# The last half tile of a gated block: maximum over two and two chunks, evictions exchanged between ScalarE and VectorE, down, output and store by two column halves

**Profiler page.** The page is one execution under the profiler, slowest core; times in us unless marked ns, Lnnn a source line. Parts: engine busy times, 40 slices in busy tenths (PEclk is TensorE's granted clock), DMA queues, the critical chain, the costliest instruction groups (busy, mean ns, idle before and its releaser), DMA issues.

```text
span 604.5 us, 18405 instructions
## 1 busy us (share of the span) xinstructions
PE 579.7 (96%) x6584; PEld 340.3 (56%) x6584; DVE 529.8 (88%) x1152; ACT 449.5 (74%) x922; POOL 125.8 (21%) x284
## 2 busy tenths in 40 slices
PE   8997779999999999999999999999999999999996
PEld 4744445656565565656565565656565565656452
DVE  3899998998989898998989898998989899897964
ACT  4789779687786868687786868687686868687662
POOL 3255052120121212020121212031121212021100
PEclk9999879999999999999999999999999999999999
DMA  8958132050504114060503205050502305030000
GB/s 304 383 199 300 46 122 72 21 193 2 195 17 142 67 38 171 3 206 0 192 17 120 90 23 186 0 209 0 188 21 91 118 18 192 3 106 1 20 36 35
DMA packets 44113, 62.68 MB, mean 104 GB/s; under 512 B 1848, under 2 KB 25648, under 8 KB 44080
## 3 DMA queue, kind: packets, MB, share of 16 engines
q1 hardware_dynamic: 44080, 62.24, 29.3%
HBM read 53.72 MB, written 8.51 MB: 103 GB/s over the span
## 4 chain that ended last, share of the span: by engine, by line
PE 77%; DVE 8%; ACT 6%; issue 5%; POOL 2%; DMA 1%; DVEq 0%; SPq 0%; ACTq 0%; POOLq 0%
PE yb L1230 16%; PE gb L1204 16%; PE ub L1204 16%; PE tp L1251 8%; PE ab L1238 7%; PE ab L1218 4%; PE tp L1278 3%; PE ab L1261 2%; PE ab L1239 2%; POOL stage L446 2%; DVE stage L806 1%; PE ab L1312 1%; ACT wgT L535 1%; ACT wdT L535 1%; DMA xs<-in_x 1%
## 5 line engine op out<-in xcount | busy, mean ns | idle before, releaser
L1204 PE MATMUL gb<-wgT,xqT 128*128 128x512 bf16 x512 | 133.5, 384 | 0.1
L1204 PE MATMUL ub<-wuT,xqT 128*128 128x512 bf16 x512 | 132.8, 382 | 0.6 <-DVE stage L806 0.5
L1230 PE MATMUL yb<-wdT,stage 128*128 128x512 bf16 x512 | 120.6, 380 | 1.8 <-ACT stage L557 1.8
L543 ACT ACTIVATE relu<-gb 128x512 f32<-128x512 f32 x128 | 75.1, 587 | 45.9 <-PE gb L1204 45.6
L806 DVE TENSOR_TENSOR stage<-relu,ub 128x512 f32<-128x512 f32 x128 | 86.8, 678 | 15.4 <-ACT relu L545 14.5
L1204 PEld LDWEIGHTS ub<-wuT,xqT 128*128 128x128 bf16 x512 | 49.7, 99 | 64.0 <-DVE stage L806 5.4
L545 ACT ACTIVATE relu<-relu 128x512 f32<-128x512 f32 x128 | 80.8, 631 | 4.1
L933 DVE SCALAR_TENSOR_TENSOR dmat<-ab,dmat 128x384 f32<-128x384 f32 x128 | 65.0, 548 | 19.0 <-POOL dmat L454 13.5
L1230 PEld LDWEIGHTS yb<-wdT,stage 128*128 128x128 bf16 x512 | 47.1, 98 | 49.9 <-ACT stage L557 1.1
L1204 PEld LDWEIGHTS gb<-wgT,xqT 128*128 128x128 bf16 x512 | 46.1, 101 | 45.1 <-issue 1.3
L454 POOL TENSOR_SCALAR_AFFINE_SELECT dmat<-dmat 128x256 f32<-128x256 f32 x128 | 55.4, 461 | 62.9 <-ACT dmat L603 50.4
(11 more groups left out here) (131 smaller groups left out, 896.4 us busy)
## 6 DMA issues: line engine op xcount, KB each, us to landing
dmat<-max_rows SPq DMA_DIRECT2D x15, 1024.0 KB, 5.0
values<-in_ctx_v SPq DMA_DIRECT2D x16, 520.0 KB, 7.6
xs<-in_x SPq DMA_DIRECT2D x16, 512.0 KB, 5.8
cT<-in_ctx_t SPq DMA_DIRECT2D x16, 512.0 KB, 6.9
out<-stage SPq DMA_DIRECT2D x32, 256.0 KB, 2.0
stage<-in_w_gate SPq DMA_DIRECT2D x4, 1024.0 KB, 12.8
stage<-in_w_up SPq DMA_DIRECT2D x4, 1024.0 KB, 13.8
stage<-in_w_down SPq DMA_DIRECT2D x4, 1024.0 KB, 7.1
```

The costliest lines, as they stand in the source:

```text
L543: nc.scalar.activation(relu[:, c % 2, :], gb[c % 2][:, :], ACT.Relu).then_inc(g_free, 1)
L1204: last = nc.tensor.matmul(bank[c % 2][:, :], xqT[par][:, t, d, :], w[:, d, c * CH:(c + 1) * CH], start=(d == 0), stop=(d == KD - 1))
L1230: done = nc.tensor.matmul(yb[:, :], hqT[:, c, :], wdT[:, c, :], start=(c == 0), stop=(c == KF - 1))
```

**Old kernel.**

| what | value |
|---|---|
| time, median of 3 runs | 606.54 us (606.44 to 607.38) |
| the profiled execution: its own time, its span | 606.26 us, 604.5 us |
| TensorE / VectorE / ScalarE busy | 96% / 88% / 74% of the span |
| VectorE busy from 588.0 to 590.5 us | 1.41 of 2.50 us |
| TensorE busy from 590.5 to 594.4 us | 3.87 of 3.90 us |
| TensorE busy from 594.4 to 597.6 us | 1.07 of 3.20 us |
| TensorE busy from 597.6 to 601.2 us | 3.60 of 3.60 us |
| TensorE busy from 601.2 us to the end of the span | 0.01 of 3.30 us |
| granted clock of TensorE in each of these stretches | 1.00 of full speed |
| store of an output tile | 256 KB, 2.0 us from issue to landing (median) |

**Computes.**

```python
def act_quant(x):
    scale = 127.0 / jnp.clip(jnp.max(jnp.abs(x), axis=-1, keepdims=True), EPS, None)
    return jnp.clip(jnp.round(x * scale), -128.0, 127.0) / scale
def bitlinear(x, w):
    return act_quant(x) @ weight_quant(w).T
...
x = x + jnp.tanh(g_xattn[0]) * _L0_xattn_ref(_layernorm(x), ctx_1024, ctx_1024, ...)
# the feed-forward step, hidden width 2048
g, u = bitlinear(xn, w_gate), bitlinear(xn, w_up)
h = jnp.square(jax.nn.relu(g)) * u
x = x + jnp.tanh(g_ffn[0]) * bitlinear(h, w_down)
```

**Modification.** All of it concerns tile 1 of the last sequence. The first maximum is over two chunks (1024 columns) and stands ahead of the eviction of tile 0's second bank; the second one is over the other two chunks and the first maximum (1025 columns). VectorE evicts the first bank of transposes and ScalarE the second. The down product is made in two passes of 256 output columns, the first into the bank it had, the second into a bank of the gate products. Output and store follow each pass.

```diff
@@ sync
-            store(LAST, 1)
+            for e in range(2):
+                cols = slice(D // 2 * e, D // 2 * (e + 1))
+                sp.wait_ge(o_ready, 2 * B + e)
+                sp.dma_start(out[LAST:B, P:S, cols].rearrange("o p d -> p (o d)"), ot[1][:, cols]).then_inc(out_done[1], 16)
...
@@ scalar
-            hidden_cols(LAST, 1)
+            act.wait_ge(y_full, 2 * LAST + 1)
+            act.wait_ge(a_full[1], hidden_use(LAST, 1) + 1)
+            nc.scalar.activation(hqT[:, KF // 2:KF, :], abh[1].rearrange("p (k s) -> p k s", s=P), ACT.Copy,
+                                 bias=-MAGIC16).then_inc(a_free[1], 1)
@@ vector
-            def hidden_max(b, t, part):
+            def hidden_max(b, t, part, chunks=NC - 1):
...
+                if n is None:
+                    hidden_max(b, 1, 0, NC // 2)
                 hidden_cols(b, 0)
                 hidden(b, 1, 2)
...
-                hidden_max(b, 1, 0)
+                if n is not None:
+                    hidden_max(b, 1, 0)
                 hidden(b, 1, 3)
-                hidden_max(b, 1, 1)
+                if n is not None:
+                    hidden_max(b, 1, 1)
+                else:
+                    hidden_max(b, 1, 1, NC // 2)
...
-            hidden_cols(LAST, 1)
-            output(LAST, 1, LAST % 2)
+            dve.wait_ge(a_full[0], hidden_use(LAST, 1) + 1)
+            dve.wait_ge(y_full, 2 * LAST + 1)
+            nc.vector.tensor_scalar(hqT[:, 0:KF // 2, :], abh[0].rearrange("p (k s) -> p k s", s=P), MAGIC16, None,
+                                    ALU.subtract).then_inc(a_free[0], 1)
+            for e, bank in enumerate((yb, gb[0])):
+                cols = slice(D // 2 * e, D // 2 * (e + 1))
+                dve.wait_ge(y_full, 2 * B + e)
...
+                nc.vector.scalar_tensor_tensor(ot[1][:, cols], bank[:, cols], dq[:, 1:2], x2[LAST % 2][:, 1, cols],
+                                               ALU.mult, ALU.add).then_inc(o_ready, 1)
@@ tensor
-            down(LAST, 1, 0, KF)
+            pe.wait_ge(o_ready, 2 * LAST + 1)
+            pe.wait_ge(g_free, 8 * LAST + 7)
+            for e, bank in enumerate((yb, gb[0])):
+                cols = slice(D // 2 * e, D // 2 * (e + 1))
+                for c in range(KF):
+                    if e == 0 and c % (KF // 2) == 0:
+                        pe.wait_ge(a_free[c // (KF // 2)], hidden_use(LAST, 1) + 1)
+                    done = nc.tensor.matmul(bank[:, cols], hqT[:, c, :], wdT[:, c, cols], start=(c == 0), stop=(c == KF - 1))
+                done.then_inc(y_full, 1)
```

More of the change, by code:

```diff
@@ L407, in _ @@
             schedule(sp, step)
-            store(LAST, 1)
+            for e in range(2):
+                cols = slice(D // 2 * e, D // 2 * (e + 1))
+                sp.wait_ge(o_ready, 2 * B + e)
+                sp.dma_start(out[LAST:B, P:S, cols].rearrange("o p d -> p (o d)"), ot[1][:, cols]).then_inc(out_done[1], 16)
             for t in range(T):
-                sp.wait_ge(out_done[t], 16 * B)
+                sp.wait_ge(out_done[t], 16 * (B + t))
         @block.gpsimd
@@ L807, in hidden @@
                                         ALU.mult).then_inc(h_done, 1)
-            def hidden_max(b, t, part):
+            def hidden_max(b, t, part, chunks=NC - 1):
                 if part == 0:
-                    dve.wait_ge(h_done, 8 * b + 4 * t + 3)
-                    nc.vector.tensor_reduce(h[t][:, FF:FF + 1], h[t][:, 0:3 * CH], axis=AX_X, op=ALU.max,
+                    dve.wait_ge(h_done, 8 * b + 4 * t + chunks)
+                    nc.vector.tensor_reduce(h[t][:, FF:FF + 1], h[t][:, 0:chunks * CH], axis=AX_X, op=ALU.max,
                                             apply_absolute_value=True).then_inc(quant_step, 1)
@@ L817, in hidden_max @@
                     dve.wait_ge(quant_step, QUANT_K * (2 * b + t) + 1)
-                    nc.vector.tensor_reduce(hmax[:, t:t + 1], h[t][:, 3 * CH:FF + 1], axis=AX_X, op=ALU.max,
+                    nc.vector.tensor_reduce(hmax[:, t:t + 1], h[t][:, chunks * CH:FF + 1], axis=AX_X, op=ALU.max,
                                             apply_absolute_value=True).then_inc(quant_step, 1)
@@ L1173, in _ @@
             schedule(dve, step)
-            hidden_cols(LAST, 1)
-            output(LAST, 1, LAST % 2)
+            dve.wait_ge(a_full[0], hidden_use(LAST, 1) + 1)
[5 more added lines that the diff above has]
+                dve.wait_ge(y_full, 2 * B + e)
+                if e == 0:
+                    dve.wait_ge(dq_ready, 2 * B)
+                    dve.wait_ge(out_done[1], 16 * LAST)
+                nc.vector.scalar_tensor_tensor(ot[1][:, cols], bank[:, cols], dq[:, 1:2], x2[LAST % 2][:, 1, cols],
+                                               ALU.mult, ALU.add).then_inc(o_ready, 1)
         @block.tensor
```

**Predicted.** The kernel was taken as bound by TensorE (96% busy) almost to the end, then a serial tail. Gains 0.65 + 0.33 + 0.3 + 0.1 - 0.1, about 1.3 us of 606.54, gave 605.2 us, range 604.6 to 605.9.

**Effect.** The kernel needs nearly the same time, 0.42% less.

| | before | after |
|---|---|---|
| time, median of 7 runs each | 606.54 us (604.96 to 607.38) | 603.73 us (603.38 to 604.05) |
| ratio | | 0.9958 (95% interval 0.9945 to 0.9971) |
| the profiled execution: time, span | 606.26 us, 604.5 us | 604.05 us, 602.3 us |

The change gains 2.55 us by the ratio, 1.8 to 3.3 us by its interval (the medians differ by 2.81 us).

What follows compares the result with a forecast made beforehand.

Steps and rivals of the forecast that it cites:

- Faster by over 0.2%: Whole kernel: time falls by more than 0.2% (1.21 us); chance 0.62, against 0.34 within 0.2% and 0.04 slower.
- the four savings: Serial tail, last token tile: maximum 0.65 us, evictions 0.33, last output 0.3, last store 0.1.
- the maximum over two and two chunks: VectorE's maximum, last tile: last multiplication starts 1.2 us earlier, second maximum takes about 0.55 more; net gain about 0.65 us.
- The first bank of transposes evicted by VectorE: Eviction before the last down product: 0.69 instead of 1.02 us, so down starts 0.33 us earlier.
- Half-width products: Last down product: 32 products of 256 columns for 16 of 512 keep 3.61 us, with 0.1 to 0.2 us loss allowed.
- the fear that weight loads would pace them: Last down product: 32 products take near twice 3.61 us, time about 608.3 us; strongest way to end slower, slower chance 0.04.
- The shorter last output: Last output of the tail: shrinks from 0.75 to about 0.45 us, gain 0.3.
- the last store: End of the tail: last store carries 128 instead of 256 KB, gain 0 to 0.2 us, 0.1 in the sum.
- the tail's worth was taken as the length of one chain: Last token tile: the change alters only its path, so its worth is one chain's length, about 1.3 us.

**Why the prediction was right in direction and wrong in size.**

**The direction was right, and so was the chain behind it.** Faster by over 0.2% was held the likeliest case. The kernel ends in a serial tail, and each of the four savings came where it was put. The chain measures 1.64 us shorter, 0.27% of the time, with TensorE's clock whole, so the direction did not hang on luck.

**The terms of the chain.** The forecast put the maximum over two and two chunks instead of three and one at 0.65 us; it was 0.70. The first bank of transposes evicted by VectorE was put at 0.33 us, ScalarE's 1.02 against VectorE's 0.69; it gave 0.39, as VectorE also starts its eviction 0.65 us after the first transpose where ScalarE started 0.71 us after it. Half-width products were to lose 0.1 us and lost 0.04: 16 took 1.74 us, 0.109 us each, against 0.22 for one of full width, so the fear that weight loads would pace them was unfounded. (The time given for that fear, 608.3 us, is 0.5 us under its own terms: 606.54 + 3.61 - 1.38 = 608.8. Nothing else used it.) The shorter last output was put at 0.3 us and gave 0.27.

**The term of the chain that was most mis-sized is the last store.** It was given 0.1 us, halfway into a range of 0 to 0.2. The wait for the last store fell from 1.7 to 1.4 us, and the time from the last output's end to the span's end from 2.5 to 2.2 us. The kernel before stored 256 KB after its last output; now only 128 KB come after it. The Trainium skill ("DMA: Bandwidth & Descriptors", "Anatomy of one DMA") gives a transfer a fixed part of about 2.0 us and a variable one of its bytes over 436 GB/s, fitted for a DMA issued from another engine's queue. By its variable part 128 KB less is 0.3 us, an estimate from the page, and this case's 0.3 us agrees. By both parts the last store would take 2.6 us before and 2.3 us after; the traces have 2.0 and 1.7 us from issue to landing, and they decide. The chain as a whole is worth 1.64 us and not 1.3. Taken off the 606.54 us that the prediction started from, that would still be 604.90 us, within its range.

**The step that failed: the tail's worth was taken as the length of one chain in one trace, with the last down product at 3.61 us in every execution.** That is the main cause of the miss. In a part of the executions of the kernel before, TensorE's granted clock falls to half (1.2 of 2.4 GHz) in that very product, after it has waited 1.34 us for the quantised values and 0.82 us for the evictions. One such execution was traced: the clock reads 0.50 from about 597 to 600 us, from the product's start to the last output's start it is 5.34 us instead of 3.65, and the execution took 606.89 us where two more of the same kernel, traced unchanged beside it with the clock whole, took 604.77 and 605.12. Of the timed runs beside the changed kernel, 5 of 7 of the kernel before lay at 606.44 us or more and the other two at 604.96 and 605.65. The change shortens the waits to 0.64 and 0.43 us, and of its 14 timed executions none lay above 604.19 us, where a fall would have put one near 605.4.

**The longer chain and the falls together give the measured gain.** How often the clock falls is counted here by the times alone, at 606.4 us or more, as these executions have no traces; an execution with a late opening can be counted wrongly (the traced one at 606.26 us had its clock whole). With 5 of 7 executions of the kernel before at 1.69 us more, the mean gain should be 1.64 + 5/7 x 1.69 = 2.85 us; the two means, 606.49 and 603.73 us, differ by 2.76. In a second set of runs only 5 of 30 executions of the kernel before lay at 606.4 us or more. There the sum is 1.64 + 5/30 x 1.69 = 1.92 us, and the two means, 605.55 and 603.77 us, differ by 1.78 (1.94 us by the ratio of 0.9968). So the gain depends on how often the clock falls in the kernel before, while the changed kernel's median is the same in both, 603.73 and 603.75 us.

**That it is the waits, and not the halves or the opening, is what filling them shows.** With the down product, output and store by halves as the only change, 6 of 10 executions took 605.8 us or more, and the traced one had the clock at 0.50 and 5.36 us for the 32 products. That kernel is the whole change with its two long waits put back, and the whole change had none in 14. With eight products of constants added in the two waits, the kernel with the halves alone had none of 12 above 605.42 us and the median went from 605.86 to 604.79. In the kernel before, the same filling left 1 of 12 above 606.4 us where 7 of 23 beside it were. That last count alone could be chance; the two filled kernels together have 1 of 24. For the kernel before, the direct evidence is the trace at 606.89 us. The Trainium skill ("TensorE: Matmul & The Clock Gate", Part 1) says that a gate passes half or all of the clock's pulses by how busy TensorE has been lately, and that the point of the change varies from run to run with where the work falls. The traces agree with the two levels (0.50 and 1.00). They fit the rest, as the same kernel with the same waits of 1.34 and 0.82 us kept its clock in three traces and lost it in one, but what decides in which no run here shows.

**Why it did not show beforehand.** The three times of the kernel before were 606.44, 606.54 and 607.38 us, and the profiled execution, with the clock whole in the tail, took 606.26. That execution had a late opening: it made its first output at 95.0 us (93.6 to 94.0 in the three later traces) and started its tail at 590.76 us, later than every other trace. So it looked like its neighbours and hid that with a whole clock the kernel usually takes about 605.2 us.

**What stays open.** Why the falls are more frequent in one set of runs than in another isn't shown. Nor is which wait matters most: the maximum alone, which halves the first wait, had 0 of 10 executions at 605.8 us or more, the evictions alone, which halve the second, 1 of 10, and by the rate of 7 in 30 beside them either count could be chance.

**What to carry to other kernels.**

A serial tail costs more than its chain when TensorE waits in it: look at the granted clock in the stretch after the waits, not only at TensorE's busy time, which reads 1.00 at either level. Where the timed runs of a kernel fall into two groups, one profile shows only one of them; price a change in both, and weigh them by how often each occurs. Take more than one trace of the kernel before, and compare where its tail starts. Shortening or filling a wait can then gain more than the wait, and a change that only rearranges the work behind the wait (here the halves alone) can gain nothing until the wait itself is dealt with.

**What the runs showed of the hardware.**

- With the halves alone the granted clock fell from 1.00 to 0.50 after TensorE had been busy for 2.02 of 4.00 us, with waits of no more than 1.35 us and 16 transposes between them, and stayed low for about 3 us though TensorE was busy throughout. The kernel before, busy for 2.01 of the same 4.00 us in its execution at 604.77 us, kept 1.00. A full-width product at the low level took 0.43 us (weight loads at 597.26, 597.69, 598.12 us in the trace of the kernel before at 606.89 us) instead of 0.22.
- One fall costs 1.69 us of a 605 us kernel (0.28%), more than the maximum and the exchanged evictions together gain (1.09 us).
- With eight products of 512 columns that feed nothing in the waits, the halves alone had no execution above 605.42 us in 12, against 6 of 10 at 605.8 us or more without. They cost the chain nothing: with the waits filled, the last down product still started 3.40 us after the scale, as without (3.39).
- Products of 256 columns with a weight load each ran at 0.109 us, half of the 0.22 us of the 512-column ones, so the weight loads stayed hidden.
